# Attention of an audio tower: scores computed in both orders with heads in row quarters, and its steps placed by a table

## The chip, the cores and the metric

The kernel runs on one core of a Trainium2 chip. The time is that of one execution on the device, in microseconds. Lower is better.

## What is computed

Sixteen audio clips of 40,000 samples go through a convolutional tokenizer (249 tokens of 192 channels for each clip), and then through four residual blocks: attention, a soft mixture of experts, a second attention with Sinkhorn normalisation, and a routed block with its feed-forward part. The change is in the first attention block alone, which gets the layer-normalised tokens. Cut to what matters:

```python
h = _L0_tok_ref(x, ...)                                    # (16, 249, 192)
h = h + _L0_attn_ref(_layernorm(h), qkv_weight, qkv_bias, proj_weight, proj_bias)
...
def _L0_attn_ref(x, qkv_weight, qkv_bias, proj_weight, proj_bias):
    num_heads = 12; head_dim = 16; scale = head_dim ** (-0.5)
    global_max_x = jnp.abs(x).max(axis=(0, 1))
    max_weight = jnp.abs(qkv_weight).max(axis=0)
    channel_scale = _round_ln_pow2(global_max_x ** 0.35 / max_weight ** 0.65)
    h = jnp.einsum('bnc,mc->bnm', x / channel_scale, qkv_weight * channel_scale) + qkv_bias
    q, k, v = ...                                          # each (16, 12, 249, 16)
    attn = jax.nn.softmax(jnp.einsum('bhnd,bhmd->bhnm', q, k) * scale, axis=-1)
    out = jnp.einsum('bhnm,bhmd->bhnd', attn, v)
    return out.reshape(B, N, C) @ proj_weight.T + proj_bias
```

All of it is float32.

## The kernel before

The program has five phases, one after the other: tokenizer, attention, mixture, Sinkhorn attention, routed block. The tokens of all clips stay in SBUF (`hres`) between them. Each phase works on two clips at a time, one in each of two lanes; a lane has its own buffers and four of the eight PSUM banks (`l.ps`, banks 0 to 3). A turn of the loop treats one clip in each lane, so there are eight turns. A clip's 249 tokens lie in two tiles of 125 (padded to 250 = `TP`). The 12 heads are kept in three groups (`NG`) of four (`HG`); a head has a slot of 32 partitions, of which 16 hold its values.

Each engine runs its own list of stages in program order, and semaphores hold it where it needs another engine's result. `lanes_apart` (L113) writes the two lanes' stages alternately, the second lane 5 stages (`ATTENTION_LAG`) behind the first; the same order holds on every engine.

For one clip the attention phase (L837 onwards, `phase_attention`) does this:

- VectorE reads the clip, takes the statistics of the layer norm (GpSimdE gives the reciprocal root) and applies it (L734 to L751); TensorE transposes the result (L592), ScalarE copies it out with the channel scale (L948).
- TensorE projects queries and keys (`pe_project_padded`, L602) and values (L610). VectorE copies queries and values out with their biases (L774, L779). ScalarE copies each head's keys by itself into `kpad` (`act_keys`, L766, 12 instructions): a head's keys lie there in its 32 partitions, and the other 96 are zero.
- Scores (`pe_scores`, L638): for each of 6 units of two heads, 2 heads x 2 query tiles, each matmul with all 128 rows against `kpad`, 250 columns wide. VectorE takes each head's row maximum (L694), ScalarE makes each exponential by itself (`act_unit_exp`, L685) with the negated maximum as its bias and the row sum as an accumulated output: 24 exponentials of 125x249.
- TensorE transposes the exponentials (`pe_transpose_scores`, L648, 48 transposes), VectorE and ScalarE copy them out in turns (L698, L702).
- The reciprocal sums are spread to the rows of the heads by matmuls (L672) and copied (L710, L711); the weighted sum over the values follows (`pe_weighted_sum`, L719), in column quarters: four matmuls that write 32 partitions each. VectorE scales (L1036), TensorE projects back (L727), VectorE adds to the residual (L1040).

A float32 matmul shows in the trace as two passes, each with its own load of weights; so the counts of passes are twice those of instructions.

Of the kernel before, what the change touches and what calls it, by code (L numbers as in the profile page):

```python
# [27 lines left out]
CLIPS = 16  # L28
# [84 lines left out]
def lanes_apart(eng, lanes, stages, count, lag):  # L113
# [25 lines left out]
    for i in range(count - lag, count):  # L139
        run(second, i, turns - 1)  # L140

# [464 lines left out]

def pe_project_values(pe, l, wt, bank):
# [184 lines left out]
ATTENTION_LAG = 5  # L792


class AttentionLane:


    def __init__(self, a, ps):
# [8 lines left out]
        self.kpad = a.sb("kpad", [P, HEADS, TP])  # L807
        self.v = a.sb("v", [HT, 2, HEADS, SLOT])
        self.neg = a.sb("neg", [HT, 2, HEADS])
        self.den = a.sb("den", [HT, 2, HEADS])  # L810
        self.eq = a.sb("eq", [HT, NG, HG, 2, TP])
        self.e = a.sb("e", [HT, NG, HG, 2, TP])
        self.ctx = a.sb("ctx", [P, NG, TP])
        self.rden = a.sb("rden", [P, NG, TP])
# [12 lines left out]
        self.s_max, self.eq_in, self.e_out = a.sems("s_max", "eq_in", "e_out")  # L827
        self.e_in_even, self.e_in_odd, self.den_in = a.sems("e_in_even", "e_in_odd", "den_in")
        self.den_out, self.rden_in, self.pv_out = a.sems("den_out", "rden_in", "pv_out")
        self.ctx_in, self.proj_out, self.zeroed = a.sems("ctx_in", "proj_out", "zeroed")  # L830
        self.chain, self.h_done = a.sems("chain", "h_done")


def phase_attention(nc, w, hres, gmax):

    DVE_LINKS = 3

    READ, NORMED, TRANSPOSE, PROJECT, VALUES = range(5)
    SCORES = VALUES + 1
    TURNED = SCORES + UNITS  # L840
    ROWS = TURNED + UNITS
    WEIGHTED, BACK = ROWS + 1, ROWS + 2
    count = BACK + 1
    with ExitStack() as st:
# [4 lines left out]
        wo = A.sb("wo", [P, NG, C])  # L849
        vb = A.sb("vb", [P, 2 * C])  # L850
        qb, kb = A.sb("qb", [P, NG]), A.sb("kb", [P, NG])
# [20 lines left out]
        def _(pool):  # L872
# [9 lines left out]
            def stages(i, it, l):  # L882
                if i == READ:
                    pool.wait_ge(l.ln_in, it + 1)
                    pool_rstd(pool, l, half).then_inc(l.ln_rstd, 1)

            lanes_apart(pool, L, stages, count, ATTENTION_LAG)

        @block.tensor
        def _(pe):  # L890
            pe.wait_ge(loaded, 8 * 16)
            pe.wait_ge(ready, 2)
            for l in L:
                pe.wait_ge(l.zeroed, 4)

            def stages(i, it, l):
                if i == TRANSPOSE:
# [3 lines left out]
                if i == PROJECT:  # L901
                    pe.wait_ge(l.xt_in, it * 2 + 2)
# [1321 lines left out]
```

## Time and profile before

| | us |
|---|---|
| median of three runs | 3837.93 |
| the runs | 3837.18, 3837.93, 6022.98 |
| the profiled execution | 3836.79 |
| its span | 3835.0 |

The page's first part, for the whole program:

| engine | busy us | share of the span |
|---|---|---|
| PE (matmuls) | 3176.1 | 83% |
| PEld (weight loads) | 2221.4 | 58% |
| DVE (VectorE) | 1787.6 | 47% |
| ACT (ScalarE) | 1891.5 | 49% |
| POOL (GpSimdE) | 163.9 | 4% |

All times of the rows are microseconds from the span's start, unless marked ns. Matmuls are pipelined, so the next call of matmuls starts before the last has ended: in a list of calls the distance of the starts tells what a call costs TensorE, and its length tells when its result is there. PEclk is TensorE's granted clock: 1.00 is 2.4 GHz, 0.50 is 1.2 GHz, and what lies between is a mixture of the two over the stretch.

### The profile page before, as it was taken

What the parts mean: (1) busy time and instruction counts of PE and PEld (TensorE: products, weight loads), DVE (VectorE), ACT (ScalarE), POOL (GpSimd) and SP (SyncE); (2) the same over time, 40 slices, a digit from 0 to 9 for tenths busy, and PEclk for the clock granted to TensorE, in tenths of its full rate; (3) what the DMA queues carried; (4) which work ended last, traced back from release to release, by engine and by line L of the source; (5) the groups of instructions that cost most, each with busy time, mean ns of one, the idle gap of its engine ahead of it and who ended that gap; (6) DMA issues with size and microseconds to landing.
All of it is one profiled execution on the core that took longest, in us unless ns stands there. A gap on an engine that the chain in (4) does not pass through costs nothing. (4 is left out here: it accounts for less than half of the span.)

```text
span 3835.0 us, 57591 instructions
## 1 busy us (share of the span) xinstructions
PE 3176.1 (83%) x21104; PEld 2221.4 (58%) x21104; DVE 1787.6 (47%) x4973; ACT 1891.5 (49%) x4258; POOL 163.9 (4%) x258
## 2 busy tenths in 40 slices
PE   6787787887886788888797888888888858888888
PEld 3343343434333677776565667666666746676776
DVE  4445445344353445454554345434534545545553
ACT  5465455464562566664334356436534524444443
POOL 0000000000000000000110000000000000000000
PEclk9787887887877899999557999999999987878788
DMA  0000000000000000000000000000000010000000
GB/s 23 2 2 4 2 2 4 2 2 4 0 0 16 1 1 0 0 0 6 1 0 23 2 1 1 2 2 1 1 2 2 1 51 5 4 4 4 4 4 9
DMA packets 13117, 18.58 MB, mean 5 GB/s; under 512 B 2651, under 2 KB 11152, under 8 KB 12816
## 3 DMA queue, kind: packets, MB, share of 16 engines
q1 hardware_dynamic: 12944, 16.21, 1.4%
q8 instruction: 116, 1.90, 0.2%
q14 instruction: 57, 0.47, 0.0%
HBM read 13.14 MB, written 3.06 MB: 4 GB/s over the span
## 5 line engine op out<-in xcount | busy, mean ns | idle before, releaser
L437 PE MATMUL tok_psum<-tok_h,tok_cw 128*128 128x500 f32 (+2 forms) x1504 | 742.1, 645 | 61.8 <-ACT tok_h L362 61.1
L437 PEld LDWEIGHTS tok_psum<-tok_h,tok_cw 128*128 128x128 f32 x1504 | 309.8, 215 | 401.5 <-issue 326.9
L515 DVE BATCH_NORM_STATS2 tok_stats<-tok_h 128x6 f32<-128x500 f32 (+2 forms) x256 | 170.0, 664 | 544.4 <-ACT tok_h L388 544.0
L362 ACT ACTIVATE tok_h<-tok_h,tok_aff 128x1000 f32<-128x1000 f32 (+4 forms) x272 | 311.7, 1154 | 151.8 <-DVE tok_aff L540 151.1
L388 ACT ACTIVATE tok_h<-tok_psum,tok_vecs 128x500 f32<-128x500 f32 (+1 forms) x256 | 169.8, 663 | 342.7 <-PE tok_psum L437 217.0
L694 DVE TENSOR_REDUCE sink_neg<-sink_psum 125x2 f32<-125x498 f32 x384 | 238.1, 671 | 122.0 <-PE sink_psum L638 78.1
L1550 ACT ACTIVATE sink_row<-sink_psum 128x750 f32<-128x750 f32 x96 | 76.5, 797 | 336.8 <-PE sink_psum L659 336.8
L638 PE MATMUL sink_psum<-sink_kpad,sink_q 128*125 128x250 f32 x768 | 188.0, 391 | 33.9 <-ACT sink_kpad L766 30.7
L685 ACT ACTIVATE att_eq<-att_psum,att_neg 125x249 f32<-125x249 f32 x384 | 174.7, 480 | 53.1 <-DVE att_neg L694 52.9
L638 PE MATMUL att_psum<-att_kpad,att_q 128*125 128x250 f32 x768 | 181.4, 381 | 22.0 <-ACT att_kpad L766 13.1
L638 PEld LDWEIGHTS sink_psum<-sink_kpad,sink_q 128*125 128x125 f32 x768 | 144.3, 195 | 59.6 <-ACT sink_kpad L766 36.3
L374 ACT ACTIVATE tok_h<-tok_psum,tok_vecs 128x500 f32<-128x500 f32 (+2 forms) x288 | 158.0, 635 | 38.4 <-DVE tok_stats L509 38.2
L1533 ACT ACTIVATE sink_km<-sink_psum,sink_neg 125x250 f32<-125x250 f32 x384 | 152.0, 534 | 43.3 <-DVE sink_neg L694 42.1
L411 PE MATMUL tok_psum<-tok_winT,tok_w 120*128 120x500 bf16 (+2 forms) x288 | 126.6, 511 | 51.8 <-ACT tok_h L374 36.5
L694 DVE TENSOR_REDUCE att_neg<-att_psum 125x2 f32<-125x498 f32 x192 | 121.1, 673 | 100.4 <-PE att_psum L638 100.4
L685 ACT ACTIVATE sink_kt<-sink_psum,sink_neg 125x249 f32<-125x249 f32 x384 | 154.6, 547 | 25.8 <-DVE sink_neg L694 25.6
L638 PEld LDWEIGHTS att_psum<-att_kpad,att_q 128*125 128x125 f32 x768 | 139.8, 189 | 45.9 <-ACT att_kpad L766 16.6
L509 DVE BATCH_NORM_STATS2 tok_stats<-tok_psum 128x6 f32<-128x500 f32 (+2 forms) x288 | 157.2, 613 | 19.0 <-PE tok_psum L411 17.8
L659 PE MATMUL sink_psum<-sink_km,sink_a 125*32 125x250 f32 (+1 forms) x2304 | 131.5, 374 | 11.6 <-DVE sink_a L1609 11.6
L648 PE MATMUL sink_psum<-sink_ident,sink_km 125*125 125x125 f32 x768 | 108.2, 286 | 33.3 <-ACT sink_km L1533 30.6
L659 PE MATMUL sink_psum<-sink_kt,sink_b 125*32 125x250 f32 (+1 forms) x2304 | 133.2, 378 | 3.0 <-issue 3.0
L766 ACT ACTIVATE sink_kpad<-sink_psum,sink_kb 32x250 f32<-32x250 f32 x192 | 88.7, 462 | 92.6 <-PE sink_psum L602 90.4
(342 smaller groups left out, 5537.1 us busy)
## 6 DMA issues: line engine op xcount, KB each, us to landing
tok_x<-in_x SPq DMA_DIRECT2D x16, 157.4 KB
out_h<-rout_o SPq DMA_DIRECT2D x16, 93.8 KB
out_h<-rout_o SPq DMA_DIRECT2D x16, 93.0 KB
rout_vec<-in_r_rows SPq DMA_DIRECT2D x1, 1344.0 KB
tok_cw<-in_cw SPq DMA_DIRECT2D x1, 896.0 KB
rout_w<-in_r_w SPq DMA_DIRECT2D x1, 768.0 KB, 7.2
sink_vec<-in_s_rows SPq DMA_DIRECT2D x1, 576.0 KB, 5.0
rout_w<-in_r_w SPq DMA_DIRECT2D x1, 576.0 KB, 8.9
```

The lines of the kernel that those rows point to most:

```text
L362: act.activation(flat, flat, ACT.Gelu_apprx_tanh, bias=l.aff[:, 1:2], scale=l.aff[:, 0:1]).then_inc(l.gelu, 1)
L374: act.activation(dst, l.ps[:, k % 4, 0:n * HT].rearrange("c (g p) -> c g p", p=HT), ACT.Identity, bias=vecs[:, 0, 0:1]).then_inc(l.evac, 1)
L388: act.activation(l.h[layer][:, a:a + m, :].rearrange("c r p -> c (r p)"), l.ps[:, (len(conv0) + k) % 4, 0:m * HT], ACT.Identity, bias=vecs ...
L411: pe.matmul(l.ps[:, k % 4, 0:n * HT], w0[:, v * CH:(v + 1) * CH], l.winT[:, g:g + n, :].rearrange("k g t -> k (g t)"), start=True, stop=Tr ...
L437: last = pe.matmul(l.ps[:, j % 4, 0:inside * HT], cw[:, 3 * (layer - 1) + t, :], src[:, first:first + stride * (inside - 1) + 1:stride, :] ...
L509: l.last = dve.bn_stats(l.stats[:, k, :], l.ps[:, k % 4, 0:real]).then_inc(l.seen, 1)
L515: l.last = dve.bn_stats(l.stats[:, c, :], l.h[layer][:, a:a + m, :].rearrange("c r p -> c (r p)")[:, 0:m * HT - (a + m == ROWS[layer])])
L638: last = pe.matmul(l.ps[0:HT, hq, t * TP:(t + 1) * TP], l.q[:, g, t * HT:(t + 1) * HT], l.kpad[:, h, :], start=True, stop=True)
L659: last = pe.matmul(l.ps[SLOT * hq:SLOT * (hq + 1), g, 0:TP], col[0:n, t, h:h + 1].to_broadcast([n, SLOT]), k[0:n, g, hq, t, :], start=(t = ...
L685: last = act.activation(dst[:, g, hq, t, 0:TOK], l.ps[0:HT, hq, t * TP:t * TP + TOK], ACT.Exp, bias=shift[:, t, h:h + 1], **acc)
L694: dve.tensor_reduce(dst[:, :, h], src, AX_X, ALU.max, negate=True).then_inc(done, 1)
L1533: last = act.activation(l.km[:, g, hq, t, :], l.ps[0:HT, hq, t * TP:(t + 1) * TP], ACT.Identity, bias=l.neg[:, t, h:h + 1])
```

## The change

**Scores twice, in row quarters.** `kpad` is gone. Keys lie as the queries do (`k`, four heads in the four quarters of 32 partitions). `pe_scores_by_query` computes a group's scores (4 heads x 2 tiles) with matmuls of 32 rows, one head to a bank; they serve only for the maximum. The negated maxima are written into the slot `shift`, transposed (`pe_shift_rows`) and added to the queries in a spare row, against which the keys hold a one. `pe_scores_by_key` then computes the scores again with keys and queries swapped: they come out transposed and with the maximum taken off. So the exponential needs neither a bias nor a transposition after it.

**One exponential per group.** ScalarE makes one exponential of 125x2000 for four heads, VectorE one maximum over the four banks. The sums come out of the weighted sum through a column of ones in `v`; after a copy (`craw`) and six transposes (`pe_slots_to_tokens`) VectorE takes the reciprocals and multiplies. The context is transposed back (`pe_transpose_into`) for the projection, which has 97 rows of contraction with the bias in the last one. The biases of queries, keys and values are in the weights in the same way, so three small loads are gone.

**Steps by a table, banks singly.** `lanes_timed` takes the place of `lanes_apart`. Each step has a number in `ATTENTION_AT`; a lane starts its next clip after `ATTENTION_PERIOD`, the other lane half of it later; each engine's steps are written in the order of these numbers. A lane's next clip is begun while its last is still in work: `TR` waits for `craw` alone, not for the end of the clip.

The diff, cut to its core:

```diff
+def lanes_timed(eng, lanes, stages, at, period):
+    turns = CLIPS // len(lanes)
+    line = sorted(((t + n * period / len(lanes)) % period, n, int((t + n * period / len(lanes)) // period), i)
+                  for n in range(len(lanes)) for i, t in at.items())
+    deep = max(behind for _, _, behind, _ in line)
...
+def pe_scores_by_query(pe, l, g):
+    for t in range(2):
+        for hq in range(HG):
+            rows = slice(SLOT * hq, SLOT * (hq + 1))
+            last = pe.matmul(l.ps[0:HT, hq, t * TP:(t + 1) * TP], l.q[rows, g, t * HT:(t + 1) * HT],
+                             l.k[rows, g, :], start=True, stop=True)
+    return last
...
+def dve_group_max(dve, l, g, row):
+    src = l.ps[0:HT, 0:HG, 0:2 * TP].rearrange("p q (t j) -> p t q j", t=2)[:, :, :, 0:TOK]
+    return dve.tensor_reduce(l.shift[:, :, g, :, row], src, AX_X, ALU.max, negate=True)
+
+def act_group_exp(act, l, g, dst):
+    return act.activation(dst[:, g, :, :, :].rearrange("p q t i -> p q (t i)"), l.ps[0:HT, 0:HG, 0:2 * TP], ACT.Exp)
...
-ATTENTION_LAG = 5
+ATTENTION_PERIOD = 243.0
+ATTENTION_AT = {
+    "READ": 0.0, "RSTD": 6.1, "NORM": 7.8, "TR": 69.4, "XT1": 72.2, "XT0": 85.0, "Q0": 91.1, "Q1": 120.5,
...
+                if i == "TR":
                     pe.wait_ge(l.xn_in, it + 1)
-                    pe.wait_ge(l.h_done, it)
+                    if not_first(it):
+                        pe.wait_ge(l.craw_in, it)
                     pe_transpose_tokens(pe, l, l.xn, ident).then_inc(l.xn_t, 1)
...
+                if i == "K2":
+                    if not_first(it):
+                        pe.wait_ge(l.h_done, it)
+                    pe_project_slots(pe, l, wk, BANKS_KS, (2,))
...
+                for g in range(NG):
+                    if i == f"S{g}":
+                        if g == 0:
+                            pe.wait_ge(l.q_in, it + 1)
+                            pe.wait_ge(l.k_in, it + 1)
+                            pe.wait_ge(l.v_in, it + 1)
+                            pe.wait_ge(l.v_too, it + 1)
+                        else:
+                            pe.wait_ge(l.s_max, it * NG + g)
+                        pe_scores_by_query(pe, l, g).then_inc(l.s_out, 1)
+                if i == "SH":
+                    pe.wait_ge(l.s_max, it * NG + NG)
+                    pe_shift_rows(pe, l, ident).then_inc(l.shift_t, 1)
+                for g in range(NG):
+                    if i == f"T{g}":
+                        if g == 0:
+                            pe.wait_ge(l.q_shifted, it + 1)
+                        else:
+                            pe.wait_ge(l.e_in, it * NG + g)
+                        pe_scores_by_key(pe, l, g).then_inc(l.st_out, 1)
+                for g in range(NG):
+                    if i == f"W{g}":
+                        pe.wait_ge(l.e_in, it * NG + NG)
+                        pe_weighted_group(pe, l, l.v, l.e, g).then_inc(l.pv_out, 1)
+                if i == "TK":
+                    pe.wait_ge(l.craw_in, it + 1)
+                    pe_slots_to_tokens(pe, l, ident).then_inc(l.tokens_out, 1)
+                if i == "CT":
+                    pe.wait_ge(l.ctx_in, it + 1)
+                    pe_transpose_into(pe, l, l.ctx, ident, 2).then_inc(l.ctx_t, 1)
+                if i == "BACK":
+                    pe.wait_ge(l.ctxT_in, it + 1)
+                    pe_project_tokens(pe, l, l.ctxT, wo, 3).then_inc(l.proj_out, 1)
...
+                if i == "KE":
                     act.wait_ge(l.k_out, it + 1)
...
+                if i == "CR":
+                    act.wait_ge(l.pv_out, (it + 1) * NG)
+                    act.activation(l.craw[:], l.ps[:, 0:NG, 0:TP], ACT.Copy).then_inc(l.craw_in, 1)
```

The other steps: `READ`, `NORM` (VectorE) and `RSTD` (GpSimdE) are the layer norm; `XT1` (VectorE) and `XT0` (ScalarE) copy the transposed tokens; `Q0` to `Q2`, `K0` to `K2`, `V0`, `V1` are the projections; `QE`, `VE` (VectorE) and `KE` (ScalarE, which takes half of the values too) copy them out; `M0` to `M2` are the maxima, `QA` adds the shift to the queries, `E0` to `E2` are the exponentials, `CX` (VectorE) scales the context, `CTXT` (ScalarE) copies its transpose, `BACKADD` (VectorE) adds to `hres`.

**The order on TensorE.** Before, in the first turn, while lane 0 transposes its exponentials and lane 1 computes its scores (`att_0_` and `att_1_` are the lanes, `kpad` marks scores, `eq` transposes of exponentials; x4 is two heads):

```order
L638 MATMUL att_psum<-att_1_kpad,att_1_q 125x250 x4
L648 MATMUL att_psum<-att_ident,att_0_eq 125x125 x8
L638 MATMUL att_psum<-att_1_kpad,att_1_q 125x250 x4
L648 MATMUL att_psum<-att_ident,att_0_eq 125x125 x8
L638 MATMUL att_psum<-att_1_kpad,att_1_q 125x250 x4
L648 MATMUL att_psum<-att_ident,att_0_eq 125x125 x8
```

One such pair follows the other, six of them to a clip. Now, the half of a turn that begins with lane 0's first scores by key (`L697` is T0, T1, T2; `L664` the values' V0 and V1; `L647` with `wk` K0 to K2 and with `wq` Q0 to Q2):

```order
L697 MATMUL att_psum<-att_0_q,att_0_k 125x250 x8
L664 MATMUL att_psum<-att_wv,att_1_xt 125x192 x2
L647 MATMUL att_psum<-att_1_xt,att_wk 128x250 x4
L697 MATMUL att_psum<-att_0_q,att_0_k 125x250 x8
L647 MATMUL att_psum<-att_1_xt,att_wk 128x250 x2
L664 MATMUL att_psum<-att_wv,att_1_xt 125x192 x2
L697 MATMUL att_psum<-att_0_q,att_0_k 125x250 x8
```

Lane 1's projections now stand between lane 0's groups of scores. The rest of the same half turn (`L687` is S0, S1, S2; `L725` W0 to W2; `L734` TK; `L624` TR; `L678` CT; `L656` BACK; `L706` SH):

```order
L687 MATMUL att_psum<-att_1_k,att_1_q 125x250 x8
L725 MATMUL att_psum<-att_0_e,att_0_v 32x250 x16
L687 MATMUL att_psum<-att_1_k,att_1_q 125x250 x8
L725 MATMUL att_psum<-att_0_e,att_0_v 32x250 x8
L734 MATMUL att_psum<-att_ident,att_0_craw 125x128 x6
L624 MATMUL att_psum<-att_ident,att_0_xn 96x125 x4
L687 MATMUL att_psum<-att_1_k,att_1_q 125x250 x8
L678 MATMUL att_psum<-att_ident,att_0_ctx 96x125 x4
L647 MATMUL att_psum<-att_0_xt,att_wq 128x250 x2
L656 MATMUL att_psum<-att_wo,att_0_ctxT 125x192 x4
L706 MATMUL att_psum<-att_ident,att_1_shift 128x125 x6
L647 MATMUL att_psum<-att_0_xt,att_wq 128x250 x4
```

Lane 0 ends one clip there and begins its next between lane 1's three groups of scores; behind the last row stands lane 1's T0, and the second half of the turn has the same rows with the lanes exchanged.

**The order on ScalarE.** Before, in the first turn (`L685` the exponentials of one head, `L766` the keys):

```order
L685 ACTIVATE att_0_eq,att_0_den<-att_psum,att_0_neg 125x249 x2
L766 ACTIVATE att_1_kpad<-att_psum,att_kb 32x250 x12
...
L685 ACTIVATE att_0_eq,att_0_den<-att_psum,att_0_neg 125x249 x2
```

Now, in the half turn in which lane 1 makes its exponentials (the first row is E0 and E1, then KE of lane 0, then E2):

```order
L718 ACTIVATE att_1_e<-att_psum 125x2000 x2
L1120 ACTIVATE att_0_k<-att_psum 128x2x249
L1122 ACTIVATE att_0_k<-att_psum 128x249
L1123 ACTIVATE att_0_v<-att_psum 125x12x16
L718 ACTIVATE att_1_e<-att_psum 125x2000
L1130 ACTIVATE att_1_craw<-att_psum 128x750
L1116 ACTIVATE att_1_xt<-att_psum,att_inv_cs 96x250
L1133 ACTIVATE att_1_ctxT<-att_psum 96x500
```

The last exponential of one lane is behind the other lane's keys.

## Rows read from the trace of the kernel before

**Rows 1.** Busy time by stretch (start:end, length, PE, PEld, DVE, ACT, POOL, clock, DMA, GB/s).

```profile
1252.94:1815.57 562.63, 485.13 (x3840) 407.22 (x3840) 263.30 (x496) 341.18 (x1073) 11.16 (x16) 0.98 0.00 0
1341.10:1409.60 68.50, 60.07 (x475) 50.38 (x475) 32.90 (x62) 41.82 (x133) 1.39 (x2) 0.98 0.00 1
```

**Rows 2.** The loop's turns: the residual's register instruction on VectorE, once a turn.

```profile
L1040 DVEq FUSED_REGOPS  x7: 86/86/93, 1341.1 to 1752.2; - x7
```

**Rows 3.** Groups in the attention phase: line, shape, count | busy, mean ns | idle before.

```profile
L638 PE MATMUL att_psum<-att_kpad,att_q 128*125 128x250 f32 x768 | 181.4, 381 | 22.0 <-ACT att_kpad L766 13.1 <-ACT att_eq L685 8.7
L685 ACT ACTIVATE att_eq<-att_psum,att_neg 125x249 f32<-125x249 f32 x384 | 174.7, 480 | 53.1 <-DVE att_neg L694 52.9
L694 DVE TENSOR_REDUCE att_neg<-att_psum 125x2 f32<-125x498 f32 x192 | 121.1, 673 | 100.4 <-PE att_psum L638 100.4
L648 PE MATMUL att_psum<-att_ident,att_eq 125*125 125x125 f32 x768 | 103.1, 279 | 31.5 <-ACT att_eq L685 29.0 <-ACT att_e L702 2.5
L698 DVE COPY att_e<-att_psum 125x1000 f32<-125x1000 f32 x48 | 57.4, 1196 | 37.1 <-PE att_psum L648 36.3
L774 DVE TENSOR_SCALAR att_q<-att_psum,att_qb 128x250 f32<-128x250 f32 x48 | 20.0, 471 | 60.2 <-PE att_psum L602 60.2
L970 DVE MEMSET att_kpad<- 128x3000 f32 x2 | 5.1, 2558 | 2.3 <-PEq L180 1.7 <-issue 0.6
```

**Rows 4.** TensorE in order of time: start, length, line, passes (x).

```profile
1579.06 1.04 PE L648 MATMUL att_psum<-att_ident,att_eq 125*125 125x125 f32 x8
1579.93 1.85 PE L638 MATMUL att_psum<-att_kpad,att_q 128*125 128x250 f32 x8
1581.62 1.03 PE L648 MATMUL att_psum<-att_ident,att_eq 125*125 125x125 f32 x8
```

**Rows 5.** All engines in order of time, around one clip's end.

```profile
1586.89 1.01 ACT L702 ACTIVATE att_e<-att_psum 125x1000 f32<-125x1000 f32 x1
...
1587.06 1.14 PE L648 MATMUL att_psum<-att_ident,att_eq 125*125 125x125 f32 x8 [1.84 <-ACT att_eq L685]
...
1588.13 1.49 PE L672 MATMUL att_psum<-att_ident,att_den 125*32 125x125 f32 x48
...
1589.68 0.59 ACT L710 ACTIVATE att_rden<-att_psum 128x500 f32<-128x500 f32 x1 [1.78 <-PE att_psum L672]
1590.16 0.37 ACT L711 ACTIVATE att_rden<-att_psum 128x250 f32<-128x250 f32 x1
...
1590.61 2.75 PE L719 MATMUL att_psum<-att_e,att_v 125*32 125x250 f32 x48
...
1593.29 1.14 PE L648 MATMUL att_psum<-att_ident,att_eq 125*125 125x125 f32 x8
1593.42 0.94 DVE L1036 TENSOR_TENSOR att_ctx<-att_psum,att_rden 128x750 f32<-128x750 f32 x1 [3.78 <-PE att_psum L719]
...
1594.42 2.22 PE L727 MATMUL att_psum<-att_wo,att_ctx 128*125 128x192 f32 x12
...
1596.67 0.56 DVE L1040 TENSOR_TENSOR hres<-att_h,att_psum 125x384 f32 x1 [1.01 <-PE att_psum L727]
```

**Rows 6.** The first clip: setup's end, then all engines in order of time.

```profile
1252.94 0.36 DVE L734 TENSOR_SCALAR att_h<-hres 125x384 f32<-125x384 f32 x1
...
1256.19 1.04 PE L592 MATMUL att_psum<-att_ident,att_xn 125*96 125x125 f32 x4 [23.43 <-DVE att_xn L751]
...
1258.22 4.89 PE L602 MATMUL att_psum<-att_xt,att_wq 96*128 96x250 f32 x12 [0.99 <-ACT att_xt L948]
```

**Rows 7.** Busy time by stretch: twice in the routed block, then the mixture and the Sinkhorn phase.

```profile
3184.00:3186.60 2.60, 2.60 (x26) 2.60 (x26) 0.22 (x1) 0.49 (x4) 0.00 (x0) 1.00 0.02 6
3186.70:3191.00 4.30, 4.30 (x48) 4.23 (x51) 0.00 (x0) 1.04 (x2) 0.00 (x0) 0.60 0.00 0
1824.00:2035.00 211.00, 179.20 (x704) 121.33 (x704) 104.19 (x476) 66.89 (x239) 25.19 (x34) 0.53 0.00 0
2120.00:2180.00 60.00, 55.82 (x868) 38.66 (x860) 14.19 (x52) 14.82 (x21) 1.39 (x2) 1.00 0.01 2
```

More of the change, by code:

```diff
@@ L604, in pe_project_padded, with pe_project_slots, pe_project_tokens @@
     return last
+CK = (CW, CW + 1)
+def pe_project_slots(pe, l, wt, banks, groups):
+    for g in groups:
+        b, at = banks[g]
+        for c, rows in enumerate(CK):
+            last = pe.matmul(l.ps[:, b, at:at + TP], wt[0:rows, c, g, :], l.xt[0:rows, c, :],
+                             start=(c == 0), stop=(c == 1))
+    return last
+def pe_project_tokens(pe, l, src, wt, bank):
+    for t in range(2):
+        for c, rows in enumerate(CK):
+            last = pe.matmul(l.ps[0:HT, bank, t * C:(t + 1) * C], src[0:rows, c, t * HT:(t + 1) * HT],
+                             wt[0:rows, c, :], start=(c == 0), stop=(c == 1))
+    return last
@@ new lines, in pe_project_tile, with values_in, pe_transpose_into @@
+def pe_project_tile(pe, l, wt, t, bank):
+    for c, rows in enumerate(CK):
+        last = pe.matmul(l.ps[0:HT, bank, TP:TP + C], l.xt[0:rows, c, t * HT:(t + 1) * HT], wt[0:rows, c, :],
+                         start=(c == 0), stop=(c == 1))
+    return last
+def values_in(l, bank):
+    return l.ps[0:HT, bank, TP:TP + C].rearrange("p (h d) -> p h d", d=D)
+def pe_transpose_into(pe, l, src, ident, bank):
+    for t in range(2):
+        for c, rows in enumerate(CT):
+            at = c * TP + t * HT
+            last = pe.transpose(l.ps[0:rows, bank, at:at + HT], src[:, t, c * CW:c * CW + rows], ident[0:HT, 0:HT])
+    return last
@@ new lines, in pe_weighted_group, with pe_slots_to_tokens @@
+def pe_weighted_group(pe, l, vals, e, g):
+    for t, keys in enumerate(TILE_TOK):
+        for hq in range(HG):
+            last = pe.matmul(l.ps[SLOT * hq:SLOT * (hq + 1), g, 0:TP], vals[0:keys, t, HG * g + hq, :],
+                             e[0:keys, g, hq, t, :], start=(t == 0), stop=(t == 1), skip_group_check=True)
+    return last
+def pe_slots_to_tokens(pe, l, ident):
+    for t in range(2):
+        for g in range(NG):
+            last = pe.transpose(l.ps[0:HT, 2 + t, g * P:(g + 1) * P], l.craw[:, g, t * HT:(t + 1) * HT], ident[:])
+    return last
@@ L967, in _ @@
+            lanes_timed(act, L, stages, ATTENTION_AT, ATTENTION_PERIOD)
         @block.vector
@@ L1038, in stages @@
+                if i == "BACKADD":
                     dve.wait_ge(l.proj_out, it + 1)
-                    clip = it * len(LANES) + l.lane
-                    dve.tensor_tensor(hres[:, bass.ds(clip, 1), :, :].rearrange("p b t c -> p (b t c)"),
-                                      l.h[:].rearrange("p t c -> p (t c)"), l.ps[0:HT, 3, 0:2 * C],
-                                      ALU.add).then_inc(l.h_done, 1)
-                    dve.wait_ge(l.h_done, it + 1)
-                    l.links.end()
```

263 lines of the change are left out of this document (149 added, 114 removed), and 4 rows, old and new, of the table ATTENTION_AT.

## The prediction

> **What bounds the kernel now.** I read first the busy times by stretch, then the groups, then calls in order of time.
>
> The attention phase lies from 1252.94 to 1815.57, 562.6 us of the span of 3835.0 [rows 1]. The edit is inside it, apart from a few memsets and loads ahead of it. A turn of the loop, two clips, takes 68.5 us: seven marks once a turn lie from 1341.1 to 1752.2, so 411.1 / 6 [rows 2]. In one such turn TensorE is busy for 60.1 of 68.5 us at a clock of 0.98, ScalarE for 41.8, VectorE for 32.9 [rows 1]. So TensorE is the bound, and about 8 us a turn are its waits. ScalarE and VectorE wait mostly for matmuls, and TensorE for the exponentials: 31.5 us before the transposes over the whole phase [rows 3].
>
> **What a call costs.** Eight passes of 250 columns cost TensorE 1581.62 - 1579.93 = 1.69 us, 0.211 a pass; eight of 125 columns 1579.93 - 1579.06 = 0.87, 0.109 a pass. A call's result is there one last pass after its last start: 1.85 - 7 x 0.211 = 0.37 [rows 4]. In column quarters four passes run side by side: 48 of them take 2.75 us, a set of four (2.75 - 0.37) / 11 = 0.216 [rows 5]. A pass of 192 columns costs (2.22 - 0.33) / 11 = 0.17. From matmul's end to VectorE's start, and from VectorE's end to the next matmul, 0.06 us pass [rows 5].
>
> **The open price: row quarters.** Two kinds of calls are new. S and T have 8 matmuls, 16 passes, each with 32 rows, 125 columns of weights, and 250 columns streamed; four heads lie in four row quarters and write four banks. No row shows four row quarters at work. The bounds:
> - nearest in kind, the column quarters: 4 sets of 0.216 = 0.86 us a call, result after 1.03;
> - loads one after the other: where 37 columns are streamed per 125 loaded, 26 passes fill 2.60 us at full clock, 0.10 each, and there the load sets the pace [rows 7]: 16 x 0.105 = 1.7 us;
> - no overlap: 16 x 0.211 = 3.4 us [rows 4].
>
> I take 0.86, since the order of issue is that of the column quarters, quarter after quarter, and neither passes nor loads meet in one quarter of rows. The other two are rivals. The Trainium skill (TensorE: Matmul & The Clock Gate, Part 3) gives 3.07 times for four row tiles, short of four; by that figure a call would be an estimated 16 x 0.211 / 3.07 = 1.10 us and the time below about 22 us later. No row here can show it.
>
> **TensorE's work.** For each clip go: 48 passes of scores at 0.211 (10.1 us), 48 of transposes at 0.109 (5.2), 48 that spread the sums (1.49 us) [rows 4, 5]. There come: S and T, 6 calls of 0.86 (5.2); TK and SH, 12 passes each at 0.11 (2.6); CT, 8 (0.9). Kept are Q and K (24 passes, 5.1), V (8, 1.3), W (2.6), TR (0.9); BACK falls from 12 passes to 8 (1.3). The sum is 19.8 us a clip against some 30 now [rows 1].
>
> **The other engines.** ScalarE: 500 columns take 0.59 and 1000 take 1.01 [rows 5], so 0.84 ns a column, and an exponential over 2000 takes 1.85 (at most 2.02, twice the 1000). Three of these are 5.6 us a clip where 24 exponentials took 24 x 0.48 = 11.5 [rows 3], and their reads of sums, the copies of exponentials and 12 copies of keys go too. With KE 1.3, CR 0.80, XT0 0.41 and CTXT 0.59 it has 8.7 us a clip. VectorE: 498 columns take 0.673, 1000 take 1.196 [rows 3], so 1.04 ns a column, and a maximum over 1992 takes 2.23. With QE 1.2 (one of 250 takes 0.47 [rows 3]), CX 0.9, QA 0.94 [rows 5], XT1 0.47, the layer norm 2.2, VE 0.35 and BACKADD 0.56 it has 13.3. Neither has more work than TensorE; but M and E now stand on the lane's chain, with TensorE free only if the other lane has work for it.
>
> **A half turn, walked through.** Both halves are alike with the lanes exchanged, so one clip is finished every half turn H. I place the steps in the order that each engine has, each at the later of its engine's and its input's time. T0 of lane 0 starts at 0.
> - T0 is done at 1.03; E0 runs from 1.09 to 2.94. TensorE meanwhile does V0, K0, K1 of lane 1 and is free at 3.2: T1 then, until 4.2. E1 4.3 to 6.1; K2 and V1 end at 5.7. KE of lane 1 stands ahead of E2 on ScalarE: 6.1 to 7.4. T2 from 6.2. E2 7.4 to 9.3.
> - S0 waits for KE: 7.5, done 8.5. M0 8.6 to 10.8. W0 and W1 wait for E2: 9.35 to 11.1, so S1 starts at 11.1, done 12.1; M1 12.2 to 14.4.
> - W2 is done at 13.0, CR 13.8. TK 13.9 to 15.2 and TR to 16.1 stand ahead of S2, which M1 would let go at 14.45: 1.6 us late. S2 is done at 17.1, M2 19.4.
> - CX and XT1 fit before M2 on VectorE. CT, Q0, then BACK behind CTXT, 18.7 to 20.0. SH is behind BACK, 20.0 to 21.3 (M2 alone would let it go at 19.4); Q1, Q2 until 22.95. QA is done at 22.4, so T0 of lane 1 starts at 22.95.
>
> So H = 22.95, with TensorE busy for 19.8. To this I add 1.5. Where the kind of tiling changes, the next call came 0.20 us late (L672 at 1588.13, where eight transposes from 1587.06 cost 0.87) and 0.09 late (L648 at 1593.29, 12 sets of 0.216 behind 1590.61) [rows 5]. In H it changes twelve times, about eight of them where TensorE sets the pace: 8 x 0.12 = 1.0; and 0.5 for the loop's register work and late semaphores, a choice. H = 24.5, a turn 49 against 68.5. The Trainium skill (TensorEngine Tiling (Array Packing), Key Properties) says that a change of tiling mode drains TensorE. By it each of the twelve changes would cost up to 0.37 - 0.21 = 0.16, an estimated 2 us for H where my sum has 1, and the time would be 15 us more. The rows agree with a delay of that size.
>
> **Fill and drain.** From lane 0's first READ to its first T0: 3.25 to TR, 2.0 to Q [rows 6], Q at half clock 4.5, V and K 3.9, KE 1.4, three rounds of S and M 3 x 3.38, SH and QA 2.5: 27.7. From lane 1's last T0: three rounds of T and E 9.0, W 2.75, then CR, TK, CX, CT, CTXT, BACK, BACKADD with hops 7.3: 19.1. Between the two T0 lie 15 H. So the phase is 46.8 + 15 H = 414 us in place of 562.6. Ahead of it two memsets of 2.56 us [rows 3] give way to small ones, and three loads go: 3 us. Nothing else of the program changes.
>
> **The sum.** 3835.0 - 562.6 - 3 + 46.8 + 15 H = 3316 + 15 H; the profiled execution has 1.8 us outside its span, and the median of the runs is 1.1 above it: 3319 + 15 H. With H = 24.5: 3686.
>
> **What hides and what could slip.** The layer norm and BACKADD of VectorE run behind QA, and end some 4 us into the next half turn; K2 waits for BACKADD and would come at 4.05. If it slips by 0.4 us more, KE and then S0 follow. This and S2 behind TK are the places where the table could cost: each us of H is 15 us.
>
> **The rivals.**
> - *The weight loads of the four row quarters go one after the other.* A call takes 1.7 us, result at 1.95. The same walk gives H = 27.5, with the 1.5 it is 29; fill and drain grow by 5: 3324 + 435 = 3759. For it: 125 columns loaded do set the pace in the routed block [rows 7], and a row quarter loads four times as many columns as a column quarter. Against: the quarters have rows of their own.
> - *The order fits badly.* A wait that the walk doesn't see, as K2 behind BACKADD, stands in each half: H = 27.5 to 31, 3731 to 3784.
> - *The row quarters don't overlap.* A call takes 3.4 us, TensorE 35 us for a clip, H = 37, fill and drain 15 more: 3334 + 555 = 3889, no change by 2%.
> - *Slower: the granted clock falls to half.* In the routed block TensorE was busy throughout for 2.60 us at 1.00 and then for 4.30 us at 0.60 with small matmuls, and in the mixture it is busy for 179 of 211 us at 0.53, so busy time alone doesn't hold the clock. If 32-row matmuls and the waits for M and E let it fall through the phase, TensorE's 19.8 us become 40, H = 43, fill and drain 19 more: 3338 + 645 = 3983. It is over 2% slower from H = 39. Against it: the Sinkhorn phase, full of column quarters, stands at 1.00 [rows 7], and TensorE's longest wait in the walk is 1.1 us, where 1.84 us stand in the phase now [rows 5] at 0.98 [rows 1].
>
> **How the numbers follow.** Forecast (H from 22.2 to 27.4, 3652 to 3730): 0.64. Loads in line: 0.13. Bad fit: 0.10. No overlap: 0.05. Half clock: 0.08. The range reaches from 3645 to 3775 and leaves out the last two and the tail of the bad fit. Faster by over 2% means under 3761; 2% is about what measurement of this kernel can tell. That takes the forecast, 0.10 of the loads and 0.07 of the fit, 0.81; slower is nearly all of the half clock, 0.07; the rest, 0.12, is the same.
>
> **What would show it.** S and T calls of 1.03 us with starts 0.86 apart would bear out the price; a length near 2 says loads in line, near 3.6 no overlap. E should be 1.85 and M 2.23 us. READ to READ of a lane should be 49 us, PEclk at 0.95 or more. If the phase is much longer than 414 us with these prices right, the order is wrong, and the wait stands before T1, S0, S2 or SH. If the prices are right and the clock is under 0.9, the clock is the step that failed.

## The result and the profile after

| | before | after |
|---|---|---|
| median | 3837.55 us | 3672.06 us (3665.59 to 3674.78, four runs) |
| profiled execution's span | 3835.0 us | 3663.8 us |
| attention, first read to the end of the last addition | 562.6 | 383.9 |
| from there to the Sinkhorn phase's first read (the mixture) | 225.7 | 222.0 |
| Sinkhorn phase, first read to the routed block's first read | 1091.2 | 1105.7 |
| from there to the end (the routed block) | 702.5 | 701.5 |

The median before is of four runs, and the ratio leaves out the slow one among them (6022.98 us). The ratio is 0.9567, with a 95% interval of 0.9548 to 0.9586: 4.3% faster. The forecast was 3686, 14 us above the median, and the range holds it. The table also shows that this is partly luck: the attention came out 30 us better than forecast, and the Sinkhorn phase, which the change does not touch, 14.5 us worse than before.

Busy time by stretch, after (columns as in [rows 1]): the whole attention phase, its filling up to lane 0's first T0, and one half turn in the loop.

```profile
1250.70:1634.60 383.90, 333.03 (x3264) 242.02 (x3264) 200.42 (x320) 134.64 (x145) 11.16 (x16) 0.95 0.00 1
1250.70:1283.10 32.40, 23.27 (x106) 17.48 (x106) 15.07 (x34) 3.29 (x6) 1.63 (x3) 0.61 0.00 1
1415.67:1437.76 22.09, 20.02 (x206) 14.66 (x205) 12.50 (x22) 8.33 (x9) 0.70 (x1) 1.00 0.00 0
```

Against [rows 1]: TensorE has 333 us to do where it had 485, ScalarE 135 where it had 341. A half turn takes 22.09 us, of which TensorE is busy for 20.02: it is still the bound, at full clock.

The groups of the attention phase, after (columns as in [rows 3]):

```profile
L714 DVE TENSOR_REDUCE att_shift<-att_psum 125x8 f32<-125x1992 f32 x48 | 107.2, 2234 | 112.9 <-PE att_psum L687 112.9
L718 ACT ACTIVATE att_e<-att_psum 125x2000 f32<-125x2000 f32 x48 | 88.2, 1837 | 119.3 <-PE att_psum L697 119.3
L734 PE MATMUL att_psum<-att_ident,att_craw 128*125 128x128 f32 x96 | 14.7, 290 | 14.7 <-ACT att_craw L1130 14.7
L706 PE MATMUL att_psum<-att_ident,att_shift 125*128 125x125 f32 x96 | 13.6, 279 | 0.4 <-DVE att_shift L714 0.4
```

M (L714) takes 2.23 us and E (L718) 1.84, as priced. TK (L734) and SH (L706) have 96 passes for 16 clips: six each, not twelve.

The half turn itself, in order of time (start, length, passes; in brackets what TensorE waited for):

```profile
1415.67 1.12 PE L697 MATMUL att_psum<-att_q,att_k 32*125 32x250 f32 x16
...
1417.48 1.85 PE L647 MATMUL att_psum<-att_xt,att_wk 96*128 96x250 f32 x8
1419.27 1.12 PE L697 MATMUL att_psum<-att_q,att_k 32*125 32x250 f32 x16
1420.32 1.11 PE L647 MATMUL att_psum<-att_xt,att_wk 96*128 96x250 f32 x4
...
1422.35 1.12 PE L697 MATMUL att_psum<-att_q,att_k 32*125 32x250 f32 x16 [0.26 <-ACT att_e L718]
...
1423.41 1.12 PE L687 MATMUL att_psum<-att_k,att_q 32*125 32x250 f32 x16
...
1425.43 1.90 PE L725 MATMUL att_psum<-att_e,att_v 125*32 125x250 f32 x32 [0.90 <-ACT att_e L718]
1427.26 1.12 PE L687 MATMUL att_psum<-att_k,att_q 32*125 32x250 f32 x16
...
1430.28 0.92 PE L734 MATMUL att_psum<-att_ident,att_craw 128*125 128x128 f32 x6 [0.92 <-ACT att_craw L1130]
1431.04 0.59 PE L624 MATMUL att_psum<-att_ident,att_xn 125*96 125x125 f32 x4
1431.56 1.12 PE L687 MATMUL att_psum<-att_k,att_q 32*125 32x250 f32 x16
1432.61 0.63 PE L678 MATMUL att_psum<-att_ident,att_ctx 125*96 125x125 f32 x4
...
1435.33 0.80 PE L706 MATMUL att_psum<-att_ident,att_shift 125*128 125x125 f32 x6
1435.97 1.86 PE L647 MATMUL att_psum<-att_xt,att_wq 96*128 96x250 f32 x8
```

The waits are the three in brackets: T2 for E1, W0 for E2, TK for the copy `craw`. Together they are 2.08 us. Lane 1's T0 starts at 1437.76. The S and T calls (L687, L697) are 1.12 us long, and the next call starts 1.05 or 1.06 behind.

### The profile page after: what moved, and what is told of

Same layout as the page of the kernel before. It is cut to its first block and busy times, and to the rows that moved or that the text cites. A ratio compares the mean times of both kernels' runs of the same rounds, so it can differ in the third digit from the quotient of the medians.

```text
span 3663.8 us, 54948 instructions
## 1 busy us (share of the span) xinstructions
PE 3030.1 (83%) x20528; PEld 2061.2 (56%) x20528; DVE 1722.4 (47%) x4800; ACT 1685.5 (46%) x3330; POOL 163.9 (4%) x258
## 5 line engine op out<-in xcount | busy, mean ns | idle before, releaser
L714 DVE TENSOR_REDUCE att_shift<-att_psum 125x8 f32<-125x1992 f32 x48 | 107.2, 2234 | 112.9 <-PE att_psum L687 112.9
L718 ACT ACTIVATE att_e<-att_psum 125x2000 f32<-125x2000 f32 x48 | 88.2, 1837 | 119.3 <-PE att_psum L697 119.3
L791 PE MATMUL sink_psum<-sink_ident,sink_kt 125*125 125x125 f32 x768 | 109.6, 288 | 16.8 <-ACT sink_kt L828 16.7
L791 PEld LDWEIGHTS sink_psum<-sink_ident,sink_km 125*125 125x125 f32 x768 | 99.6, 197 | 41.7 <-ACT sink_km L1708 35.2
```

The source lines that it names most:

```text
L791: last = pe.transpose(l.ps[0:HT, hq, v * TP + t * HT:v * TP + (t + 1) * HT], src[:, g, hq, t, v * HT:(v + 1) * HT], ident[0:HT, 0:HT])
```

## The experiments

Runs e1 to e6, d3 and d4 are one execution each, and the four runs of the changed kernel lie 9 us apart. So small effects are read from the half turn in the trace and not from the total.

**The price of the row quarters.** In the first kernel S and T use all 128 rows.

```diff
-            rows = slice(SLOT * hq, SLOT * (hq + 1))
+            rows = slice(0, P)
```

> Scores with all 128 rows in place of one quarter of 32 (each head's matmul then sums over four heads: the values are other ones, the number and width of matmuls is the same). If the overlap of the row quarters is what makes a call of 16 passes cost 1.05 us, a call now costs 16 x 0.211 = 3.4 us, TensorE has 20.0 + 6 x 2.35 = 34 us of work in a half turn of 22.09, a half turn takes 34 to 36 us, and the kernel some 3664 + 15 x 13 + 14 = 3870 us, no faster than before. Rival: the gain comes from the fewer exponentials, copies and transposes and from the order; then a half turn stays under 28 us and the kernel under 3755.

It took 3889.2 us. TensorE in order of time:

```profile
1432.58 3.54 PE L697 MATMUL att_psum<-att_q,att_k 128*125 128x250 f32 x16
1435.95 0.82 PE L664 MATMUL att_psum<-att_wv,att_xt 96*125 96x192 f32 x4
1436.61 1.86 PE L647 MATMUL att_psum<-att_xt,att_wk 96*128 96x250 f32 x8
1438.30 3.54 PE L697 MATMUL att_psum<-att_q,att_k 128*125 128x250 f32 x16
```

A call costs 3.37 us, 16 passes of 0.211 as in [rows 4], and a half turn 1468.22 - 1432.58 = 35.6, at a granted clock of 1.00. So the quarters do work side by side: 3.37 / 1.05 = 3.2 times as fast. Without that the whole gain would be gone, as the rival "no overlap" had it (3889). The Trainium skill (TensorE: Matmul & The Clock Gate, Part 3) has 3.07 times; by that the estimate was 1.10 a call, and it was nearer to the 1.05 than my 0.86.

**Why a call costs 1.05 and not 0.86.** Here each quarter does its two tiles one behind the other, where the kernel takes a tile of all four quarters first:

```diff
-    for t in range(2):
-        for hq in range(HG):
+    for hq in range(HG):
+        for t in range(2):
```

> The eight matmuls of a call in another order: both query tiles of a head one after the other, so that two matmuls in a row use the same row quarter. If overlap needs neighbours in different quarters, only one matmul in two overlaps: a call costs about 1.7 us, a half turn 25.5 (22.09 + 6 x 0.65 less what lies in waits), the kernel 3664 + 15 x 3.4 + 5 = 3720. Rival: TensorE overlaps whatever is free in any order; then a call stays at 1.05 and a half turn at 22.1.

```profile
1425.48 1.15 PE L697 MATMUL att_psum<-att_q,att_k 32*125 32x250 f32 x16 [0.29 <-ACT att_e L718]
1426.54 1.15 PE L687 MATMUL att_psum<-att_k,att_q 32*125 32x250 f32 x16
```

3674.6 us; a call still costs 1.06 to 1.08, and the half turn is 1440.98 - 1418.73 = 22.25. The rival was right, and my reason for 0.86 (the order "quarter after quarter") fell.

The passes by themselves show where the 0.2 us lie. In the changed kernel's T2 they start four at a time, at 1422.35, 1422.66, 1422.87 and 1423.09, and the first four of S0 start at 1423.41. So a set of four does cost 0.21 to 0.22, as priced; but 0.1 us more lies behind the first set and 0.1 more behind the last. The fours of this run lie in the same way. T2 and S0 have the same tiling, so these are not the price of a change of tiling, to which I had put them. They come with the row quarters, and the call beside pays too: K0 and K1 cost 1419.27 - 1417.48 = 1.79 us ahead of a T in quarters, and 1438.30 - 1436.61 = 1.69 ahead of one with all rows. Why it is so no run shows.

**The order.** The same steps and prices, but the table holds only the steps' numbers 0, 1, 2, ... and the period is their count. So a lane begins its next clip only when its last is done.

```diff
+ATTENTION_PERIOD = float(len(ATTENTION_AT))
+ATTENTION_AT = {k: float(i) for i, k in enumerate(ATTENTION_AT)}
```

> The same steps, each one unit after the last, with the other lane half of the list behind: no clip is begun before its lane's last is done in program order, as in the kernel before. If the table's overlap of two clips in a lane is what fills TensorE's waits for maxima and exponentials, a half turn takes 28 to 31 us and the kernel 3664 + 15 x 7.5 = 3777 (3750 to 3800). Rival: two lanes are enough, since a clip's chain is some 44 us and half of it 22; then a half turn stays under 24 us and the kernel under 3695.

It took 3838.9 us: all of the gain is gone, more than expected. The attention phase alone takes 562.2 us, where it took 562.6 before the change. The two halves of a turn by stretch, and TensorE in the first of them:

```profile
1419.95:1452.37 32.42, 24.33 (x205) 16.25 (x205) 12.50 (x21) 8.44 (x10) 0.69 (x1) 0.87 0.00 1
1452.37:1484.80 32.43, 26.59 (x194) 17.31 (x194) 10.07 (x17) 8.27 (x9) 0.69 (x1) 0.76 0.00 0
```

```profile
1441.94 1.12 PE L687 MATMUL att_psum<-att_k,att_q 32*125 32x250 f32 x16 [0.86 <-DVE att_shift L714]
1445.42 2.04 PE L687 MATMUL att_psum<-att_k,att_q 32*125 32x250 f32 x16 [2.36 <-DVE att_shift L714]
1449.83 1.51 PE L706 MATMUL att_psum<-att_ident,att_shift 125*128 125x125 f32 x6 [2.36 <-DVE att_shift L714]
```

Where no other lane's work stands between S1, S2 and SH, TensorE waits 2.36 us for each maximum, and the clock falls to half behind the first or the second such wait: S2 takes 2.04 us here, where a call takes 1.12 at full clock, and 1.18 in the other half, where only SH is slow (1.51 where it takes 0.80). The granted clock is 0.87 and 0.76 in the two halves. In the changed kernel's half turn the longest wait is 0.92 us and the clock 1.00. So here the order pays twice, in waits and in the clock.

**One step moved.** The prediction named S2 as late, behind TK and TR. Here TR stands behind it.

```diff
-    "READ": 0.0, "RSTD": 6.1, "NORM": 7.8, "TR": 69.4, "XT1": 72.2, ...
+    "READ": 0.0, "RSTD": 6.1, "NORM": 7.8, "TR": 71.9, "XT1": 72.2, ...
```

> The step TR of one lane placed behind S2 of the other, so that only TK stands ahead of S2. In the changed kernel M1 ends 0.88 us before S2 starts. If that lateness is on the path, S2 starts 0.6 us earlier, a half turn falls to 21.5 and the kernel by 9 us to 3655. Rival: TR feeds the token copies, Q0 and so BACK and SH behind it, and what S2 gains SH loses: a half turn of 22.1 to 22.4, the kernel 3664 to 3669.

3677.8 us, a half turn of 1442.90 - 1420.44 = 22.46, 0.37 longer than in the changed kernel:

```profile
1435.90 1.12 PE L687 MATMUL att_psum<-att_k,att_q 32*125 32x250 f32 x16
...
1438.24 1.08 PE L647 MATMUL att_psum<-att_xt,att_wq 96*128 96x250 f32 x4 [0.23 <-DVE att_xt L1193]
...
1440.47 0.80 PE L706 MATMUL att_psum<-att_ident,att_shift 125*128 125x125 f32 x6
```

S2 starts 15.46 us into the half turn and not 15.89, but SH at 20.03 and not 19.66. From TK to SH stand the same calls, only in another order; what is new is for the larger part a wait. The transposed tokens come later, so their copy XT1 on VectorE does too, and Q0 waits 0.23 us for it, which it did not in the changed kernel. So the rival had the mechanism, and its 22.4 was missed by little. To start S2 earlier gave nothing: TensorE had other work in its place.

**One exponential per group.**

```diff
-    return act.activation(dst[:, g, :, :, :]..., l.ps[0:HT, 0:HG, 0:2 * TP], ACT.Exp)
+    for hq in range(HG):
+        last = act.activation(dst[:, g, hq, :, :]..., l.ps[0:HT, hq, 0:2 * TP], ACT.Exp)
```

> The changed kernel with the exponential of a group made as four of 125x500 in place of one of 125x2000. The rows give 0.58 to 0.59 for 500 columns and 1.84 for 2000, so three groups cost ScalarE 3 x (4 x 0.50 + 0.09 - 1.84) = 0.75 us more a clip if they follow each other every 0.50 us, or 1.5 if every 0.58. E0 and E1 are on the path through KE and S0; a half turn grows from 22.09 to 22.5 to 23.1, the kernel by 6 to 15 us. Rival: ScalarE, busy for 8.3 of 22.09 us, has room and nothing moves by more than 0.2 us a half turn.

```profile
1422.47 2.02 ACT L719 ACTIVATE att_e<-att_psum 125x500 f32<-125x500 f32 x4 [1.57 <-PE att_psum L697]
```

Four exponentials of 500 take 2.02 us and one of 2000 takes 1.84. The 0.18 comes back in T2's and W0's waits (0.45 and 1.08 where 0.26 and 0.90 stood): a half turn of 22.46, some 15 x 0.37 = 6 us. The half turn is just under the 22.5 expected, and the rival (at most 0.2) is out. So making one instruction of four is worth little by itself. What else ScalarE is spared (341 us of work before, 135 after) was not taken apart by a run.

**Banks handed over singly.** K0 waits for `BACKADD`, as K2 does, in place of the copy of the context:

```diff
-                        pe.wait_ge(l.ctxT_in, it)
+                        pe.wait_ge(l.h_done, it)
```

> The changed kernel with K0 waiting for the residual's add, as K2 does, in place of the copy of the context's transpose: bank 2 is handed over with bank 3 and not by itself. In the trace K0 starts at 1417.48 and the add ends at 1418.38, so K0, K1 and T1 behind them come 0.9 us later, E1, KE and S0 too: a half turn of 23.0 us and 3664 + 15 x 0.9 = 3677. Rival: T1 has slack before it (it waits for E0 alone), and a half turn stays under 22.4.

```profile
1422.98 0.92 PE L664 MATMUL att_psum<-att_wv,att_xt 96*125 96x192 f32 x4
1424.68 1.96 PE L647 MATMUL att_psum<-att_xt,att_wk 96*128 96x250 f32 x8 [0.79 <-DVE hres L1220]
```

3687.1 us, a half turn of 1445.07 - 1421.93 = 23.14. The wait of 0.79 us and what goes with it cost 23.14 - 22.09 = 1.05 in each half turn, 15 x 1.05 = 16 us, as expected (0.9 a half turn).

**Why the Sinkhorn phase grew.** Its code and data are the same. First idea: the moment at which it begins. So VectorE was held up ahead of it in both kernels, by 5, 12 or 24 memsets:

```diff
+            for k in range(5):
+                dve.memset(idle[:], 0.0).then_inc(late, 1)
+                dve.wait_ge(late, k + 1)
```

> The changed kernel with five memsets of 0.4 us, one after the other, ahead of the Sinkhorn phase, which is otherwise untouched; that phase (first read of the phase to first read of the routed block) took 1105.7 us in the changed kernel and 1091.2 in the kernel before. If those 14.5 us come from where in the phase the granted clock happens to fall, a shift of 2 us alone moves the phase's length by more than 3 us, to anything between 1090 and 1107. Rival: something that the new attention phase leaves behind makes the phase longer; then it stays within 1104 to 1107 and the kernel is 2 us longer.

> The same five memsets in the kernel before. By the first theory the phase moves by more than 3 us from its 1091.2 us and the kernel's runs spread more than the 1 us that they do now. Rival: it stays at 1090 to 1092, the kernel at 3839 to 3840.

> The changed kernel with 12 memsets one behind the other on VectorE ahead of the Sinkhorn phase, some 5 us of delay. The phase itself, from its first read to the routed block's first read, is untouched; it took 1091.2 us in the kernel before, 1105.7 in the changed one and 1109.0 with a delay of 2 us. Theory (the moment decides: at the same wait the granted clock falls or stays, as the stretches of the phase start with the same busy times and part at one wait): the phase takes another time between 1088 and 1112, and in its clock the falls lie at other places. Rival (something of the changed kernel itself, as where its buffers lie, makes the phase slower): 1105 to 1109 again, falls at the same places of the phase. Total some 3664 + 5 and what the phase gains.

> The same with 24 memsets, some 10 us of delay. Theory (the moment decides): a time of the phase between 1088 and 1112 that need not lie between the others; of the two longer delays at least one is below 1103. Rival (the changed kernel itself): 1105 to 1109.

> The kernel before with the 12 memsets, some 5 us of delay. Theory (the moment decides): the phase may leave the 1091 to 1094 that it has had in every kernel with the long attention, up to 1110. Rival (the changed kernel itself makes it slower): 1091 to 1094 again.

| | Sinkhorn phase, us | passes between TensorE's two stops |
|---|---|---|
| before | 1091.2 | 38 |
| before, 5 / 12 memsets | 1092.3 / 1091.0 | no second stop in 54 / 38 |
| after, plain order | 1094.1 | 37 |
| after | 1105.7 | 7 |
| after, 5 / 12 / 24 memsets | 1109.0 / 1105.8 / 1105.9 | 7 / 7 / 7 |
| after, quarter twice; TR behind S2; four exponentials; K0 waits | 1106.4; 1106.4; 1105.0; 1107.2 | 7 in each |
| after, all rows | 1102.0 | 7 |

(Totals: 3675.7, 3675.3 and 3683.3 us for the changed kernel with its memsets, 3842.1 and 3843.3 for the one before.) The moment is not it: delays of up to some 13 us leave the phase within 1.1 us of its time in the kernel before and within 3.3 in the changed one, and d3 and d4 fell out as their rival said. The 1109.0 of d1 lies above both of its expectations, and the 1102.0 of the kernel with all rows below the others with 7; such differences of 3 to 4 us stay open. What goes with the larger step is the last column: 1102.0 to 1109.0 with 7, and 1091.0 to 1094.1 with the others. At the turn of the Sinkhorn loop TensorE stops, with nothing that the trace shows to wait for ("issue"); a few passes later it stops again. The column and the rows are those of the turn some 264 us into the phase. Before:

```profile
2305.30 0.92 PE L1498 MATMUL sink_psum<-sink_ident,sink_row 128*125 128x128 f32 x6 [2.34 <-issue]
2306.15 1.06 PE L672 MATMUL sink_psum<-sink_ident,sink_a 125*32 125x125 f32 x32
2308.29 0.63 PE L672 MATMUL sink_psum<-sink_ident,sink_a 125*32 125x125 f32 x16 [1.08 <-issue]
```

After:

```profile
2120.70 0.92 PE L1673 MATMUL sink_psum<-sink_ident,sink_row 128*125 128x128 f32 x6 [2.45 <-issue]
2121.54 0.29 PE L815 MATMUL sink_psum<-sink_ident,sink_a 125*32 125x125 f32 x1
2123.62 2.72 PE L815 MATMUL sink_psum<-sink_ident,sink_a 125*32 125x125 f32 x47 [1.79 <-issue]
```

Up to there the two phases run alike: in the first 249 us their busy times by stretch agree within 0.04 us. Then 6 + 1 passes stand between the stops where 6 + 32 stood, the second stop is 1.79 us where it was 1.08, and the clock falls in one and not in the other. The loop has six such turns. The second stops sum to 11.5 us after and to 4.9 before (one of the six is missing there), and the same 9792 passes keep TensorE busy for 10.1 us more. By stretch, before and after:

```profile
2306.30:2309.60 3.30, 2.10 (x52) 1.40 (x45) 1.32 (x6) 0.61 (x2) 0.00 (x0) 1.00 0.00 0
```

```profile
2121.60:2124.90 3.30, 1.51 (x30) 1.22 (x33) 1.36 (x6) 0.00 (x0) 0.00 (x0) 0.60 0.02 5
2124.90:2128.20 3.30, 3.30 (x43) 2.02 (x39) 0.00 (x0) 1.50 (x4) 0.00 (x0) 0.50 0.00 0
```

So the second idea: the stop lies at a place in TensorE's stream of instructions, and the new attention, with another number of them, has moved the loop against it. The Trainium skill (Runtime: NRT & Kernel Launch, Instruction fetch mechanics) says that the stream is fetched in blocks of 256 instructions (16 KiB), the next one while the present one runs, and that a taken branch whose target is not in the blocks held makes the engine wait for the target's. By it the stops would be the fetches of the target's block and of the next one. The trace bears this out: it has a DMA queue for instructions, which in the changed kernel moved 121 packets of 16,384 bytes:

```profile
q8 instruction: 121, 1.98, 0.2%
```

In the Sinkhorn phase such a packet comes mostly once in 100 to 150 passes. At the turn above one starts at 2117.89, the first stop ends at 2120.70, the next starts at 2121.21, and the second stop ends at 2123.62. Before, the second packet starts at 2305.79 and the stop ends at 2308.29. So it is in all six turns of both kernels: a stop ends 2.3 to 3.2 us behind the start of a packet, and the second packet starts 0.4 to 0.5 us behind the end of the first stop, whichever kernel it is. How long TensorE then stands still depends on how many passes it has before it needs the block: 7 or 38. In the run with no second stop (before, 5 memsets) the 6 passes behind the first stop took 1.63 us where they take 0.92 at full clock; so the later passes came when the block, it seems, was already there.

A pass is two instructions (load and matmul), so the place moved by 2 x 31 = 62, and 256 - 62 = 194 more would put it back. That many were put in ahead of the phase, as 388 waits, two to an instruction (the page counts 55,142 instructions where it had 54,948):

```diff
+            for k in range(PAD_TENSOR):
+                pe.wait_ge(consts, 1)
```

> The changed kernel with 194 more instructions in TensorE's stream just ahead of the Sinkhorn phase: waits on a semaphore that has long been raised, while TensorE is idle for 13 us anyway. Nothing is computed otherwise. In the changed kernel TensorE stops at the turn of the Sinkhorn loop for 2.45 us, does 7 passes, and stops again for 1.79 us with nothing that the trace shows to wait for; in the kernel before the second stop comes after 38 passes and is 1.08 us, and with the delays of VectorE (other times, same stream of TensorE) the places stayed as they were: 7 passes in the changed kernel, 38 or none in the one before. The attention of the changed kernel has another number of TensorE instructions, so the loop begins at another place of the stream; 194 more put it where, counted in blocks of 256 instructions, it was. Theory (place in the stream): the second stop comes after 38 passes again, the clock of the phase is 0.96 and the phase takes 1089 to 1096 us against 1105.7; total 3655 to 3665, with up to 6 us for the waits themselves. Rival (something else of the changed kernel, or the moment): the phase takes 1102 to 1109 and the total is 3672 to 3685.

```profile
2134.23 0.91 PE L1676 MATMUL sink_psum<-sink_ident,sink_row 128*125 128x128 f32 x6 [2.25 <-issue]
2135.08 1.06 PE L816 MATMUL sink_psum<-sink_ident,sink_a 125*32 125x125 f32 x32
2137.00 0.63 PE L816 MATMUL sink_psum<-sink_ident,sink_a 125*32 125x125 f32 x16 [0.86 <-issue]
```

The stop is back behind 6 + 32 passes, at once. The whole phase took 1101.3 us, between the two expectations, because the 194 instructions were dearer than I had put them: TensorE's first matmul came 14.0 us behind the phase's first read, and not 3.3. From that first matmul to the routed block's first read, in before, after, and after with the 194:

```profile
2044.62:3132.50 1087.88, 931.36 (x9792) 729.08 (x9792) 478.90 (x1094) 520.57 (x1185) 21.86 (x33) 0.96 0.02 4
```

```profile
1859.94:2962.30 1102.36, 941.48 (x9792) 736.12 (x9792) 478.90 (x1093) 521.27 (x1185) 21.86 (x33) 0.95 0.02 5
```

```profile
1874.03:2961.30 1087.27, 929.94 (x9792) 727.16 (x9792) 478.60 (x1094) 520.64 (x1185) 21.86 (x33) 0.96 0.02 5
```

All of the 14.5 us are back, the clock with them. The second stops sum to 6.2 us. The cause is the place of the loop in TensorE's stream, by which it meets the next fetch with 7 or with 38 passes in hand. The total was 3666.1 us (ratio to before 0.9556, 0.9540 to 0.9572), which isn't told apart from the changed kernel's 0.9567. The same shift without the 10.7 us that these instructions cost would by that estimate be worth about 10 us more; it was not tried.

**What was left untested.** No run computes the scores once, in row quarters, and transposes the exponentials as before. So what the second computing is worth by itself is not shown; by the prices, three T calls of 1.05 us stand against 48 transposes of 0.109 (5.2 us) and their copies.

## Why the prediction came out right, and where it was off

**What bounds it.** TensorE stayed the bound, with 20.02 busy of 22.09 us.

**The half turn: 24.5 forecast, 22.09 measured** (22.02 as a mean over the 15). My sum was 19.8 of calls, 1.5 for switches and register work, and 3.15 of waits (22.95 - 19.8). The calls' costs by the distances of their starts sum to some 19.8, with every gap in it. The rest is 2.2 of waits: the 2.08 in brackets and what the last pass ahead of each takes to end. Step by step:
- *Transposes.* TK, SH, CT and TR cost 0.76, 0.64, 0.47 and 0.52, together 2.4, where I had 4.4. I counted two passes for each float32 matmul, as the section on the kernel before says of all of them, and a transposition is one: six and six passes, four and four. [Rows 6] had it already, L592 with x4. -2.0.
- *S and T.* 0.86 was too little: 1.05, so six calls cost 1.1 more. The mode of work (side by side) and the 0.216 for a set of four were right; the 0.2 a call beyond them was not priced. And the projections, values and W cost some 0.9 more than priced, for the most part beside calls in quarters. For all of this I had 1.0, as eight changes of tiling at 0.12, and it took 2.0: +1.0.
- *The register work*, 0.5 by choice, did not show. -0.5.
- *Waits.* 2.2 in place of 3.15; S0 did not wait for KE, as it did in the walk. -0.9.

The sum is -2.4. The lateness that I named is there: S1 starts 0.4 behind M0's end, S2 0.9 behind M1 and not 1.6, since TK and TR are short; SH stands behind BACK by 0.35 and not by 0.6; K2 was not late at all.

**Fill and drain: 46.8 forecast, 53.7 measured.** The fill took 32.4 (forecast 27.7) and the drain from the last T0 21.2 (19.1). The stretch of the filling above has a clock of 0.61: with little work of a second lane, TensorE waits 2.35 us for M0 and runs behind that at half clock; so also at the end, TensorE in order of time:

```profile
1616.51 1.57 PE L697 MATMUL att_psum<-att_q,att_k 32*125 32x250 f32 x16 [1.96 <-ACT att_e L718]
1620.02 2.04 PE L697 MATMUL att_psum<-att_q,att_k 32*125 32x250 f32 x16 [1.94 <-ACT att_e L718]
1624.02 4.33 PE L725 MATMUL att_psum<-att_e,att_v 125*32 125x250 f32 x48 [1.96 <-ACT att_e L718]
```

I had only Q at half clock.

**"Nothing else of the program changes"** is the step that failed outright. The mixture took 3.7 us less, the Sinkhorn phase 14.5 more, the routed block 1.0 less; the first and the last were not looked into. Summed from the forecast span of 3683.5: -15 x 2.48 = -37.2 for the half turns, +6.8 fill and drain, +0.8 for the setup ahead, -3.7, +14.5, -1.0: 3663.7, against the measured 3663.8. That execution is the fastest of the four, so here the forecast was off by 20 us, and by 14 against the median.

**What of it is luck.** The number came out this near because errors took each other off: in each half turn the transposes were 2.0 us too dear and the waits 0.9, the gaps 1.0 too cheap; fill and drain were 6.8 too short, and the Sinkhorn phase's 14.5 were left out. The mechanism was right: TensorE stays the bound, filled by the other lane, with the quarters side by side.

**The rivals.** Loads in line (1.7 a call), no overlap (3.4), a badly fitting order and half clock in the loop did not come. The last two are real, though: the plain order has both (32.4 us a half turn, a clock of 0.87 and 0.76), and it took all the gain. My argument against the clock rival had been waits of at most 1.1, and they were at most 0.92. That the short waits are what keeps the clock up fits this and the plain order, but no run changed the waits alone.

## What to carry to other kernels

Heads of 16 channels in the four row quarters are worth computing the scores twice, if something fills TensorE while maxima and exponentials run; order the steps so that TensorE's waits stay short: behind waits of 1.9 to 2.4 us the passes here often stood at half clock, behind 0.92 (and one of 1.84 in [rows 5]) they did not. Price transposes by the passes in the trace, one for float32, and give each call in row quarters 0.2 us beyond its sets of four. When a change alters the number of TensorE instructions ahead of a loop, compare the untouched loops too, and look at the stops for "issue" at their turns and at the instruction queue beside them.

## What was not expected of the hardware

- Sixteen passes in four row quarters cost 1.05 us a call against 3.37 with all rows, 3.2 times, and neither the order in the call nor a change of tiling behind it mattered (1.05 to 1.08). Of the 1.05, 0.2 are gaps of 0.1 behind the first four passes and behind the last four.
- TensorE stops twice at the turn of a long loop, for 2.2 to 2.8 us and for up to 2.1 us, each ending 2.3 to 3.2 us behind the start of a 16 KiB packet on its instruction queue. Where the second stop falls depends on the number of instructions ahead: 7 passes or 38 between the two, at 14.5 us for the phase. The second stops sum to 6.6 us more, and TensorE, whose clock falls behind them, is busy for 10.1 us more with the same passes.
- 194 instructions that only wait for a semaphore already raised held TensorE up by 10.7 us, although it had 13 us of idle time there.
